# Turning the exponentials, the states and four layer inputs by transposing transfers

### Which function is being tuned?

```python
def _L0_gnn_ref(x, in_mat, out_mat, ...):         # gated unit, T = 3 iterations
    h = x
    for _ in range(T):
        a_in = jnp.einsum('nm,bmd->bnd', in_mat, h)
        a_out = jnp.einsum('nm,bmd->bnd', out_mat, h)
        av = jnp.concatenate([a_in, a_out], axis=-1)
        z = jax.nn.sigmoid(_lin(av, w3_w, w3_b) + _lin(h, u3_w, u3_b))
        r = jax.nn.sigmoid(_lin(av, w4_w, w4_b) + _lin(h, u3_w, u3_b))
        hv = jnp.tanh(_lin(av, w5_w, w5_b) + _lin(r * h, u5_w, u5_b))
        h = (1.0 - z) * h + z * hv
    return h
...
def _L1_gnn_ref(...):                              # linear attention over adj
    rel = adjacency.T[None, :, :] * jnp.einsum('bnd,bmd->bnm', q, k)
    rel = rel / jnp.linalg.norm(rel, axis=2, keepdims=True)
    return jnp.einsum('bnm,bmd->bnd', rel, v)
...
def _L2_gnn_ref(...):                              # 8 heads of 32, masked softmax
    attn = jnp.einsum('bhnd,bhmd->bhnm', q, k) * scale
    attn = jnp.where(attn_mask[None, None] == 0, -jnp.inf, attn)
    attn = jax.nn.softmax(attn, axis=-1)
    o = jnp.einsum('bhnm,bhmd->bhnd', attn, v).transpose(0, 2, 1, 3).reshape(b, n, d)
    o = o @ w_proj + b_proj
    return o + ln(o)
...
def _L3_gnn_ref(...):                              # additive attention, softmax, elu
    h = jnp.einsum('bnc,cf->bnf', x, W)
    e = jax.nn.leaky_relu(s1[:, :, None] + s2[:, None, :], negative_slope=ALPHA) * mask
    return jax.nn.elu(jnp.einsum('bij,bjf->bif', jax.nn.softmax(e, axis=2), h) + beta * h)
...
x = _layernorm(x + L0); x = _layernorm(x + L1); x = _layernorm(x + L2); x = _layernorm(x + L3)
```

### Which lines change?

Twenty turns a group are no longer made by TensorE. The float16 halves are written in the natural layout in SBUF, and SyncE's queue turns each half with a transposing transfer of 128 x 512 float16: the exponentials (probT, 8 a group), the states between iterations (nodes, 4), and the inputs x1, x2, x3 and o (8). The queries and keys are stacked by 12 transfers in place of 24. The outputs of the layer norms move from VectorE to ScalarE, as a scaled activation with a shift that VectorE makes. The row sums of the exponentials come from a column of ones beside the values, in place of ScalarE's accumulation. SyncE's transfers follow a merged order of their own, and the orders of the other engines are changed. TensorE turns the state only once a group now, at the last iteration.

```diff
-    "pe": "tateoaetalllaooletoolettoteeoletealeatlaaeooltaoteattoteaalotaeoalttaoaeae",
-    "act": "laeatolleaeteotoltalotetteoooletelealaaoeltteattaetoolotataaolaaeaatoeoaet",
-    "dve": "altoalealettoleooteteolttoeelatateelatlelaoaolttoeoaaoettataaoaetaletaeoao",
-    "pool": "laoetatotoeoaaaaaetaateelttoelalaleattaelalaooaaetleloteoottetotlteeoltoeo",
+    "pe": "eteealtotlaataoootoetotoleeaalaoaoeletlaeatlotealatltoateleatoeeoaotattela",
+    "act": "eattelaeaoettaotloloeetoooalaaeoletaoaletlaaaaalteteototeteaetaolttaloltoe",
+    "dve": "aotetelaaeelottoaeoltoeeatoealtaalelaatletooaaoltatlelteoaeoatloetteatatoo",
+    "pool": "etatleoteltlooeaottaaolataoeeealtoollteleaeltoeooettaetoalottaeatoaeaaatla",
+    "sp": "aoeoteaaltoaolottltaeoeoetettetloatetelleaattealltelalaooeaaottlaeoatoaeao",
...
+        def turned(step, g):
+            return {"x1T": (x1, x1n, x1Ts, (x1_hi, x1_lo), (x1T_hi, x1T_lo), ("rel", 0)),
+                    "x2T": (x2[g.odd], x2n, x2Ts, (x2_hi, x2_lo), (x2T_hi, x2T_lo), ("v2", 0)),
+                    "x3T": (x3, x3n, x3Ts, (x3_hi, x3_lo), (x3T_hi, x3T_lo), ("h3", GB - 1)),
+                    "oT": (o_n, o_nn, oTs, (oT_hi, oT_lo), (oTT_hi, oTT_lo), ("proj", 0))}[step]
+
+        TURNED = ("x1T", "x2T", "x3T", "oT")
...
+            def gru(step, it, g):
+                o = g.odd
+                if step == "next_x":
+                    wait_old(sp, y0_f, g, 2, 1)
+                    sp.dma_start(x_keep[o][:, :, :], x_of(g, x)).then_inc(x_kept.of(g), 16)
+                    if g.n + 1 < NG:
+                        load_x(Group(0, g.n + 1))
+                if step == "nodes" and it + 1 < ITERS:
+                    for part, made, done in ((0, hT_hi, hN_hi), (1, hT_lo, hN_lo)):
+                        wait(sp, made, g, it + 2)
+                        sp.dma_start_transpose(hNs[o][part][:, :, :, :].rearrange("p c b f -> p (c b) f"),
+                                               flat(hTs[o][part])).then_inc(done.of(g), 16)
+
+            def layers(step, k, g):
+                if step in TURNED:
+                    _, halves, dst, made, done, (reader, rk) = turned(step, g)
+                    i, _, _, s = TILE[reader, rk]
+                    wait_old(sp, s, g, 1, i + 1)
+                    for part in range(2):
+                        wait(sp, made[part], g, 1)
+                        sp.dma_start_transpose(dst[part][:, :, :, :].rearrange("p b c n -> p (b c) n"),
+                                               flat(halves[part])).then_inc(done[part].sem, 16)
+                if step == "k2T":
+                    for r, sel, made in ((0, slice(0, 3, 2), k2_hi), (2, slice(1, 3), q2_lo), (1, slice(0, 4, 3), k2_lo)):
+                        if r == 0:
+                            wait(sp, q2_hi, g, 1)
+                        wait(sp, made, g, 1)
+                        for j in range(HC):
+                            sp.dma_start(qkst[HD * r:HD * (r + 1), :, j, :], qks[HD * j:HD * (j + 1), sel, :])                                .then_inc(stacked.sem, 16)
+                if step == "probT":
+                    b, half_ = k // 2, k % 2
+                    wait_old(sp, o_f, g, 1, b + 1)
+                    for part, made, done in ((0, exs_hi, pT_hi), (1, exs_lo, pT_lo)):
+                        wait(sp, made, g, k + 1)
+                        sp.dma_start_transpose(pTs[part][:, b % 2, half_ * HC:(half_ + 1) * HC, :],
+                                               exs[part][:, k % 4, :]).then_inc(done[b].sem, 16)
+                if step == "ln_out" and k == 4:
+                    wait(sp, ln_end["ln_out"], g, 3 * GB)
+                    sp.dma_start(x_of(g, out), y_end[:, :, :]).then_inc(stored.sem, 16)
...
-                if step in ("x1T", "x2T", "x3T"):
-                    layer = int(step[1]) - 1
-                    x_now = (x1, x2[g.odd], x3)[layer]
-                    s, n = ln_sig("ln_out", (0, 1, 3)[layer])
-                    wait(pe, s, g, n + GB)
-                    for c in range(KC):
-                        for b in range(GB):
-                            r = pe.transpose(t[:, c * T + b * N:c * T + (b + 1) * N], x_now[:, b, c * P:(c + 1) * P], ident[:, :])
-                elif step == "q1T":
-                    wait(pe, x1_hi, g, 1)
-                    project_hi(t, WQK, x1Ts, True)
-                    wait(pe, x1_lo, g, 1)
-                    r = project_lo(t, WQK, x1Ts, True)
+                if step == "q1T":
+                    wait(pe, x1T_hi, g, 1)
+                    project_hi(t, WQK, by_chunk(x1Ts), True)
+                    wait(pe, x1T_lo, g, 1)
+                    r = project_lo(t, WQK, by_chunk(x1Ts), True)
...
-                        hh = half_ * HC + j
-                        cols = slice(b * N, (b + 1) * N)
-                        r = pe.matmul(t[:, j * N:(j + 1) * N], qst[:, hh, cols], kst[:, hh, cols], start=True, stop=True)
-                elif step == "probT":
-                    wait(pe, ex_f, g, k + 1)
-                    for j in range(HC):
-                        r = pe.transpose(t[:, j * N:(j + 1) * N], ex[:, k % 4, j * N:(j + 1) * N], ident[:, :])
+                        cols = slice(half_ * T + b * N, half_ * T + (b + 1) * N)
+                        r = pe.matmul(t[:, j * N:(j + 1) * N], qkst[:, 0, j, cols], qkst[:, 1, j, cols], start=True, stop=True)
                 elif step == "head_out":
                     wait(pe, v2_lo, g, 1)
-                    wait(pe, pT_hi, g, 2 * k + 2)
+                    wait(pe, pT_hi[k], g, 2)
                     for part in range(2):
                         for hh in range(H):
-                            cols = slice(hh * HD, (hh + 1) * HD)
-                            pe.matmul(t[:, cols], pTs[0][:, k % 2, hh, :], v2s[part][:, k, cols],
+                            pe.matmul(t[:, hh * (HD + 1):(hh + 1) * (HD + 1)], pTs[0][:, k % 2, hh, :],
+                                      v2s[part][:, k * H + hh, 0:HD + 1],
...
+                if step == "ln_out":
+                    if k == 1:
+                        wait_old(act, base_f, g, 2, 1)
+                    if k == 3:
+                        wait_old(act, p3_f, g, 1, 1)
+                    s, n = ln_sig("ln_shift", k)
+                    wait(act, s, g, n + 1)
+                    src_, dst = norms(g)[k]
+                    for b in range(GB):
+                        act.activation(dst[:, b, :], src_[:, b, :], ACT.Identity, bias=shift[:, k, b:b + 1],
+                                       scale=rstd[:, k, b:b + 1]).then_inc(ln_sig("ln_out", k)[0].sem, 1)
+                elif step in TURNED:
+                    src_, halves, _, made, done, _ = turned(step, g)
+                    if step == "oT":
+                        wait(act, o_f, g, GB)
+                    else:
+                        s, n = ln_sig("ln_out", (0, 1, 3)[int(step[1]) - 1])
+                        wait(act, s, g, n + GB)
+                    wait_old(act, done[0], g, 1, 1)
+                    act.activation(halves[0][:, :, :], src_[:, :, :], ACT.Copy).then_inc(made[0].sem, 1)
...
-                if step == "nodes" and it + 1 < ITERS:
-                    wait(act, hN_ps, g, it + 1)
-                    act.activation(hNs[o][0][:, :, :], cut(state, GB), ACT.Copy).then_inc(hN_hi.of(g), 1)
...
-                                           bias=nmax[:, k, j:j + 1], accum_out=rsum[:, k, j:j + 1])
+                                           bias=nmax[:, k, j:j + 1])
                     r.then_inc(ex_f.sem, 1)
                 elif step == "probT":
                     b, half_ = k // 2, k % 2
-                    scaled(pTs[0][:, b % 2, half_ * HC:(half_ + 1) * HC, :], cut(t, HC), 1.0).then_inc(pT_hi.sem, 1)
-                elif step == "oT":
-                    scaled(oTs[0][:, :, :], cut(t, KC), 1.0).then_inc(oT_hi.sem, 1)
+                    wait(act, ex_f, g, k + 1)
+                    wait_old(act, pT_hi[b], g, 1, 2)
+                    act.activation(exs[0][:, k % 4, :], ex[:, k % 4, :], ACT.Copy).then_inc(exs_hi.sem, 1)
...
-                if step == "nodes":
-                    if it + 1 < ITERS:
-                        wait(dve, hN_hi, g, it + 2)
-                        dve.tensor_tensor(hNs[o][1][:, :, :], cut(state, GB), hNs[o][0][:, :, :], ALU.subtract)\
-                            .then_inc(hN_lo.of(g), 1)
-                    else:
-                        wait(dve, x_kept, g, 1)
-                        wait(dve, hN_ps, g, it + 1)
-                        dve.tensor_tensor(y0[o][:, :, :], cut(state, GB), x_keep[o][:, :, :], ALU.add).then_inc(y0_f.of(g), 1)
+                if step == "nodes" and it + 1 == ITERS:
+                    wait(dve, x_kept, g, 1)
+                    wait(dve, hN_ps, g, 1)
+                    dve.tensor_tensor(y0[o][:, :, :], cut(state, GB), x_keep[o][:, :, :], ALU.add).then_inc(y0_f.of(g), 1)
...
```

(70 more changed lines are left out.)

147 lines of the change are left out of this document (65 added, 82 removed).

### What did one profiled run look like?

One profiled execution on the slowest core, in us unless ns is written; L12 is line 12 of the kernel. 1 busy time (PEld: TensorE's weight loads), 2 busy tenths in 40 slices (PEclk: granted clock), 3 DMA queues, 4 the chain that ended last, 5 costly groups with the idle time before them and its releaser, 6 DMA issues. The chain is left out here.

```text
span 1606.2 us, 39612 instructions
## 1 busy us (share of the span) xinstructions
PE 1413.1 (88%) x14113; PEld 1205.0 (75%) x14113; DVE 1302.1 (81%) x2875; ACT 1028.7 (64%) x2895; POOL 780.7 (49%) x745
## 2 busy tenths in 40 slices
PE   4898999999999999999999999999999999997652
PEld 3787788788878888888788878877888788775431
DVE  4356888889888888898898878988888889888664
ACT  3456776667677766676767756767776667665431
POOL 1343555555545555555455545554555555544212
PEclk9999999999999999999999999999999999999765
DMA  5001011111110111111101111111011111000100
GB/s 156 14 21 28 20 41 41 41 41 37 32 34 20 40 40 40 41 37 32 34 19 40 40 40 40 36 33 34 21 40 40 40 40 36 26 21 21 27 27 13
DMA packets 93044, 57.32 MB, mean 36 GB/s; under 512 B 15600, under 2 KB 91888, under 8 KB 92912
## 3 DMA queue, kind: packets, MB, share of 16 engines
q1 hardware_dynamic: 92912, 55.31, 12.3%
HBM read 21.70 MB, written 8.39 MB: 19 GB/s over the span
## 5 line engine op out<-in xcount | busy, mean ns | idle before, releaser
L480 POOL TENSOR_TENSOR rstd<-meanvar,half 128x2 f32<-128x2 f32 x160 | 122.2, 764 | 270.3 <-DVE meanvar L1019 270.3
L885 ACT ACTIVATE ex<-sm,nmax 128x128 f32<-128x128 f32 x512 | 199.1, 396 | 6.0 <-DVE nmax L1080 4.9
L1078 DVE TENSOR_TENSOR sm<-ST,no_edge 128x512 f32<-128x512 f32 x128 | 87.7, 685 | 40.3 <-PE ST L725 40.3
L729 PE MATMUL ST<-ident,ex 128*128 128x128 f32 x512 | 83.6, 288 | 30.9 <-ACT ex L885 26.7
L885 ACT ACTIVATION_READ_ACCUMULATOR ex<-sm,nmax 128x1 f32 x512 | 99.4, 194 | 0.0
L729 PEld LDWEIGHTS ST<-ident,ex 128*128 128x128 f32 x512 | 57.4, 145 | 48.8 <-DVE sm L1078 28.0
L1080 DVE TENSOR_REDUCE nmax<-sm 128x4 f32<-128x512 f32 x128 | 87.8, 686 | 4.4
L922 DVE SCALAR_TENSOR_TENSOR pTs_lo<-ST,pTs_hi 128x512 f16<-128x512 f32 x128 | 84.9, 682 | 7.3 <-ACT pTs_hi L787 7.3
L469 POOL TENSOR_TENSOR cand_o<-cand_o,hT_o 128x512 f32<-128x512 f32 x48 | 61.1, 1273 | 57.0 <-ACT cand_o L846 57.0
L469 POOL TENSOR_TENSOR cand_e<-cand_e,hT_e 128x512 f32<-128x512 f32 x48 | 61.1, 1273 | 56.2 <-ACT cand_e L846 56.2
L725 PE MATMUL ST<-kst,qst 96*128 96x128 f16 x512 | 52.1, 226 | 40.8 <-DMA kst<-k2s_hi 40.8
(11 more groups left out here) (329 smaller groups left out, 5663.1 us busy)
## 6 DMA issues: line engine op xcount, KB each, us to landing
qst<-q2s_hi SPq DMA_DIRECT2D x256, 32.0 KB, 1.9
kst<-k2s_hi SPq DMA_DIRECT2D x256, 32.0 KB, 1.9
out_x<-y_end SPq DMA_DIRECT2D x32, 256.0 KB, 2.2
x_in_e<-in_x SPq DMA_DIRECT2D x16, 256.0 KB, 3.0
x_keep_e<-in_x SPq DMA_DIRECT2D x16, 256.0 KB, 2.9
x_in_o<-in_x SPq DMA_DIRECT2D x16, 256.0 KB, 2.9
x_keep_o<-in_x SPq DMA_DIRECT2D x16, 256.0 KB, 3.1
qst<-q2s_lo SPq DMA_DIRECT2D x128, 32.0 KB, 1.9
```

What stands on the lines that cost most here:

```text
L480: pool.tensor_tensor(rstd[:, k, :], meanvar[:, k, :, 1], half[:, 0:GB], ALU.pow)\
L729: r = pe.transpose(t[:, j * N:(j + 1) * N], ex[:, k % 4, j * N:(j + 1) * N], ident[:, :])
L885: r = act.activation(ex[:, k % 4, j * N:(j + 1) * N], sm[:, k % 2, j * N:(j + 1) * N], ACT.Exp, bias=nmax[:, k, j:j + 1], accum_out=rsum[: ...
L1078: dve.tensor_tensor(smv, cut(t, HC), mb, ALU.add).then_inc(sm_f.sem, 1)
```

### What were the times without the change?

| | before |
|---|---|
| median time of 3 runs | 1607.77 us (1607.59 to 1608.94) |
| the profiled execution, its time | 1608.28 us |
| the profiled execution, its span | 1606.2 us |
| TensorE matmuls, busy | 1413.1 us (88%) |
| TensorE weight loads, busy | 1205.0 us (75%) |
| VectorE, busy | 1302.1 us (81%) |
| ScalarE, busy | 1028.7 us (64%) |
| GpSimd, busy | 780.7 us (49%) |
| bytes moved by DMA | 57.32 MB |

### What was predicted before the run?

TensorE was taken to bound the kernel: 44.4 us a group, less 6.2 of transposes, 37.7 at 94% busy, 40.5 with chain latency; 3.9 us times 34 to 36 periods saved gave 1460 us, range 1375 to 1670.

### What happened to the run time?

The kernel now needs 6.0% more time.

The changed kernel takes 1704.99 us, the median of 4 runs (1698.03 to 1707.51), beside 1607.68 us (1604.23 to 1608.94) for the kernel before on the same chip: 1.060 times as long, 95% interval 1.057 to 1.064. It is 97 us slower. The profiled execution took 1698.03 us, its span is 1696.1 us.

The account below looks back on a forecast made before the run.

Parts of the forecast that it names:

- The length of a group: nine in 400 us, 44.4 us: Mid-run 400 us stretch: said to hold nine groups, about 44.4 us each, with 41.6 us of TensorE.
- The last product: Whole run: 3.9 us saved a group times about 34 to 36 periods, some 140 to 150 us less.
- TensorE sets the pace, and fewer turns there make the group shorter: Mid-run: TensorE, busy 374.19 of 400 us, sets the pace; 40 fewer transposes a group shorten it.
- The size of what leaves TensorE: 6.2 us a group: TensorE: 40 transposes a group at 0.156 us each, 6.2 us removed and 35.3 us left.
- VectorE falls to 32 or 33 us, ScalarE stays at about 30: Per group: VectorE loses 5.6 us of norm outputs; ScalarE gains 4 us, saves 16 accumulator reads and two evictions.
- 37.7 us: Length of a group if TensorE, with 35.3 us of work left, remains 94% busy.
- the forecast of 40.5: Predicted length of a group in us, after some of the gain is lost to latency in chains.
- The turns put latency into chains, and that lifts the group from 37.7 to 40.5 us: Scores to projection and state to next iteration: each turn adds some 2 to 4 us where a PSUM eviction stood.
- A queue held for 1 us a turn fits: SyncE's in-order queue: 20 transposing transfers a group at 1 us each take 20 us and fit.
- The rival that I named: SyncE's queue: hold over 2.2 us a turn, group 47 us or more, about 1700 us; slower given 0.31.

### Why was the prediction wrong?

The cause of the 97 us is this. The turns by transfer came with new orders of work, which leave room for the transfers, and these orders cost more than TensorE gives back when its turns are gone. With no turns by anyone, going from the old orders to the new ones costs 156 us (1525.9 to 1682.2 us); taking TensorE's turns out in the old orders had given 82. The runs make a chain from the kernel before to the changed one. Its first step takes the turns out and brings the new row sums and the stacking by 12 transfers; each later step changes one thing.

| kernel | us | step |
|---|---|---|
| before | 1608 | |
| no turns by anyone, old orders, norm outputs on VectorE, 12 stackings, row sums by a column | 1525.9 | -82 |
| the same in the new orders | 1682.2 | +156 |
| norm outputs on ScalarE | 1643.0 | -39 |
| turns as plain copies of the same bytes | 1659.9 | +17 |
| turns as transposing transfers: the change | 1705.0 | +45 |

A chain of this kind depends on its path, and how much shows where the orders and the turns were crossed, with the norm outputs on VectorE throughout:

| | old orders | new orders |
|---|---|---|
| no turns | 1525.9 us | 1682.2 us |
| turns by transposing transfers | 2409.7 us | 1718.6 us |

With the transfers the new orders are 691 us faster than the old, without them 156 us slower. The transfers cost 884 us in the old orders and 36 us in the new. So the new orders hide the transfers well, and the price is paid in what they do to everything else. That is shown for this pair of orders: the five strings were only changed together, no third set was tried, and another might hide the transfers for less. Norm outputs on ScalarE in the old orders were not tried, nor were the new orders on the kernel before.

Why the new orders are slow is shown in part. TensorE waits 58.0 of 400 us for VectorE in them, against 13.9 in the old, and VectorE takes 2.8 us a group more for the same instructions, as more of them stand beside an instruction of GpSimd: a sum of two tiles of 128 x 512 takes 1.56 us there and 0.69 in the old orders. The group grew by 5.3 us (43.75 to 49.03 us between stores). How much of that the 2.8 us bring about, and how much a producer set wrongly against its consumer, stays open: single steps were not moved.

Point by point:

- **The length of a group: nine in 400 us, 44.4 us.** Misread. Between the stores there are 45.95 us, so the stretch holds 8.7 groups, and a group has 43.0 us of TensorE and not 41.6. The last product is off too: 3.9 us times 34 to 36 is 133 to 140 us, not 140 to 150. Neither changes the sign.
- **TensorE sets the pace, and fewer turns there make the group shorter.** Right as far as it goes. With all turns out and the old orders kept, the group went from 45.95 to 43.75 us. But TensorE had 4.7 us a group less to do and only 2.2 us of it came back; VectorE was then busy for 364 of 400 us.
- **The size of what leaves TensorE: 6.2 us a group.** Too large. I divided the busy time of a group of rows by its count (20.6 us over 132), and those busy times overlap: over TensorE's lines of the stretch they add up to 652 us where the engine was busy for 374. By the page the run without turns in the old orders has 1413.1 - 1263.8 = 149.3 us less for 1280 matmuls, 0.117 us each, 4.7 us a group. The changed kernel has only 98.5 us less, probably because more of its matmuls end at a gap.
- **VectorE falls to 32 or 33 us, ScalarE stays at about 30.** This missed. VectorE went from 39.9 to 40.2 us a group and ScalarE from 31.5 to 34.6. The shift that VectorE makes for ScalarE had no term in the sum; it takes 0.93 us in the mean, 148.7 / 32 = 4.6 us a group, though it has two elements a partition. The activation that replaced the output takes 0.59 us and not 0.4. With VectorE at 40.2 us a group, and at 39.9 even with no turns in the old orders, 37.7 us was out of reach, and the forecast of 40.5 would have wanted it busy without a gap.
- **The turns put latency into chains, and that lifts the group from 37.7 to 40.5 us.** This is the step that failed. The 2.8 us stood for all that the hand-overs cost, I had read the changed orders as part of the diff without a price of their own, and the group took 49.1 us. Before, it was 43.0 us of TensorE at work and 3.0 idle; after, 40.2 and 8.9. So TensorE kept 82% and not the 87% (35.3 of 40.5) of the forecast, and had more to do than forecast as well. In the old orders the latency is hardly hidden (with the transfers and the norm outputs on VectorE the kernel took 2409.7 us); in the new ones it is hidden but for 36 us, by orders that cost 156 us by themselves.
- **A queue held for 1 us a turn fits.** Nearly right: 1.2 to 1.27 us, about 25 us a group for 20, and with everything else some 37 of 49 us. The queue was not full: it waited for an engine for 96 of 400 us. The rival that I named, a hold over 2.2 us and a group of 47 us or more, gave the right time, 1700 us, by luck: its mechanism is not what happened. With two tiny transfers behind each plain copy, which hold the queue for some 1.8 us a turn and nearly fill it, the kernel took 1902.0 us.

### What carries over to other kernels?

An engine order that is fixed by hand or by search is part of the kernel's cost: here it was worth 156 us of 1526 with the work unchanged. When a change needs new orders, price them apart: run the same work with the hand-over in question taken out, once in the old orders and once in the new. Moving a turn of four 128 x 128 blocks from TensorE to the queue trades 0.47 us of that engine (4 x 0.117) for two transfers, each of which lands some 2.5 us after its issue, and the ten pairs of a group have to be hidden somewhere. And the busy time of one group of matmuls is not what TensorE gets back when they go: take the distance between their starts, or the engine's total. An instruction's own time can also change with the order, by what runs beside it on another engine.

### What was not expected of the hardware?

A transposing transfer of 128 x 512 float16 within SBUF holds the issuing queue for 1.19 to 1.27 us and lands 2.4 to 2.6 us after its issue starts, both by the medians of its kinds. A plain copy of the same 128 KB holds it for 0.47 us and lands after 2.0 to 2.2. The Trainium skill, page "Advanced Engine Details and Errata", section "X-Bar Transpose (TRN2)", says that transposing DMAs are as fast as regular ones on TRN2; at this size the measurement differs in both numbers, and it decides. The DMA engines' share tells the same: 0.43 of the stretch, against 0.28 with plain copies of the same bytes.

The hold of a plain transfer does not follow its bytes: a filler of 2 KB held the queue for 0.60 us in the median, a store of 256 KB for 0.40.

The shift on VectorE, 128 x 2, takes 143 ns at the least and 1213 ns in the median. In the timeline of one group the long ones run beside a GpSimd instruction of 128 x 512 and end about when it does, and a short one, at 751.66 us, starts while GpSimd is idle. The two engines in the kernel after, in order of time, and the shift over the stretch:

```profile
784.13 1.34 POOL L515 TENSOR_TENSOR base_o<-x_o,lnbeta_b 128x512 f32<-128x512 f32 x1
...
784.26 1.23 DVE L1050 SCALAR_TENSOR_TENSOR shift<-meanvar,rstd 128x2 f32<-128x2 f32 x1
...
L1050 DVE SCALAR_TENSOR_TENSOR shift<-meanvar,rstd x42: 143/1213/1231, 700.7 to 1093.2; 128x2 f32<-128x2 f32 x42
```

The Trainium skill, page "GPSIMD Engine Reference", section "Specifications", says that the SBUF interfaces of GpSimd are shared with VectorE, with contention for VectorE's instructions that have two SBUF inputs. The shift is one of those, and this trace agrees: an instruction of VectorE that has almost nothing to do took until the GpSimd instruction that it met was done (1.23 us beside one of 1.34 us).
